# Experts in twos, with the routing weights spread over 64 partitions by DMA from a DRAM table

## The diff under test

The routing weights stay in fp32. Eight tiles of them are turned at once by one transpose, ScalarE copies the result to SBUF, and SyncE stores it, tile by tile, to a DRAM table of 16 x 3168. From there two DMAs for each expert (one for an image) copy one row of 396 weights to 64 partitions each, in a ring of 8 in the SBUF tile KS, which is free by then. The selector matrix, its load, the three-part split, the broadcast matmuls and their copies go. TensorE's order becomes: first layer of two experts, then second layer of the two before them; the first layer writes 4 banks in turn instead of 2. The logits of the second part come ahead of the second group.

```diff
-            wT = sbl("wT", [W3, SEQP], BF16)
-            identb = sbl("identb", [TT, TT], BF16)
...
+            wT = sbl("wT", [P, 2, TT])
...
-            yb, gated, weight = chunks[:, 0:2, :], chunks[:, 2:5, :], chunks[:, 5:7, :]
+            yb, gated = chunks[:, 0:2, :], chunks[:, 2:5, :]
+            RING = CH
+            weight = KS[:, :].rearrange("p (n c) -> p n c", c=CW)
             ob = raw
 
-            s_wc2 = sem("moe_cleared")
+            TURNS = ((0, 0, 8), (4, 8, 12), (12, 12, 20), (20, 20, 28), (24, 28, 32))
+            s_wd = [sem(f"moe_weights_out_{n}") for n in range(len(TURNS))]
+            s_wb = [sem(f"moe_weights_spread_{n}") for n in range(RING)]
+            wd = nc.dram_tensor("moe_weights", (U, NT, TT), F32, kind="Internal").ap()
...
-            STEPS = 22
+            STEPS = 17
...
-            def weight_parts(dve, half):
-
-                for n in range(3):
-                    part = ws3[:, PARTS[half]:PARTS[half + 1], n, :]
-                    then(dve, dve.tensor_copy(part, of(r2, half)))
-                    if n < 2:
-                        then(dve, dve.tensor_tensor(of(r2, half), of(r2, half), part, ALU.subtract))
-                assert taken[0] == (half + 1) * STEPS, taken
-
-            def weights_turned(pe, k):
-
-                if k == 0:
-                    pe.wait_ge(s_wc2, 2)
-                pe.wait_ge(sm["step"], STEPS if k * TPC < PARTS[1] else 2 * STEPS)
-                if k:
-                    pe.wait_ge(sm["wtev"], k)
-                b = banks[7][:, :].bitcast(BF16)
-                parts = ws3[:, :, :, :].rearrange("p t a u -> p (t a u)")
-                for n in range(TPC):
-                    a = (k * TPC + n) * W3
-                    last = pe.transpose(b[:, n * P:n * P + TT], parts[:, a:a + P], identb[:, :])
-                last.then_inc(sm["wt"], 1)
-
-            def weights_stored(act, k):
-                act.wait_ge(sm["wt"], k + 1)
-                b = banks[7][0:W3, :].bitcast(BF16).rearrange("p (n c) -> p n c", c=P)
-                act.activation(wT[:, k * CW:(k + 1) * CW].rearrange("p (n c) -> p n c", c=TT),
-                               b[:, 0:TPC, 0:TT], ACT.Copy).then_inc(sm["wtev"], 1)
+            def weights_turned(pe, n):
+
+                t0, a, b = TURNS[n]
+                pe.wait_ge(sm["step"], STEPS if b <= PARTS[1] else 2 * STEPS)
+                if n:
+                    pe.wait_ge(sm["wtev"], n)
+                pe.transpose(banks[7][:, 0:TT], r2[:, t0:t0 + 8, :], ident[0:TT, 0:TT]).then_inc(sm["wt"], 1)
+
+            def weights_stored(act, n):
+
+                t0, a, b = TURNS[n]
+                act.wait_ge(sm["wt"], n + 1)
+                if n >= 2:
+                    _, a2, b2 = TURNS[n - 2]
+                    act.wait_ge(s_wd[n - 2], 16 * (b2 - a2))
+                r = slice((a - t0) * U, (b - t0) * U)
+                act.activation(wT[r, n % 2, :], banks[7][r, 0:TT], ACT.Copy).then_inc(sm["wtev"], 1)
+
+            def weights_out(sp, n):
+
+                t0, a, b = TURNS[n]
+                sp.wait_ge(sm["wtev"], n + 1)
+                for t in range(a, b):
+                    r = slice((t - t0) * U, (t - t0 + 1) * U)
+                    sp.dma_start(wd[:, t, :], wT[r, n % 2, :]).then_inc(s_wd[n], 16)
+
+            def weights_spread(sp, m):
+
+                k, e = divmod(m, EXP)
+                if e == 0:
+                    for n, (_, a, b) in enumerate(TURNS):
+                        if a < (k + 1) * TPC and k * TPC < b:
+                            sp.wait_ge(s_wd[n], 16 * (b - a))
+                if m >= RING:
+                    sp.wait_ge(sm["gated"], m - RING + 1)
+                for h in range(2):
+                    src = wd[h * EXP + e:h * EXP + e + 1, k * TPC:(k + 1) * TPC, :].rearrange("u t c -> u (t c)")
+                    sp.dma_start(weight[h * C:(h + 1) * C, m % RING, :], src.broadcast_to([C, CW])).then_inc(s_wb[m % RING], 16)
...
-                LAG = 6
-                TURN = 6
-
-                def turning(i):
-
-                    if i == LAG:
-                        return 0
-                    k, u = divmod(i, U)
-                    return k + 1 if u == EXP and k + 1 < CH else None
-
-                def finished(i):
-
-                    k, u = divmod(i - LAG - TURN, U)
-                    return k if u == U - 1 and 0 <= k < CH else None
+                GROUPS, PER = MIXES // 2, EXP // 2
+                UP = (0, 1, 2, 3)
+                TURN_AT = {8: 2, 9: 3, 10: 4}
+
+                def finished(g):
+
+                    k, q = divmod(g - PER - 2, PER)
+                    return k if q == 0 and 0 <= k < CH else None
...
+                    def up(i):
+                        k, u = divmod(i, U)
+                        e, h = divmod(u, 2)
+                        if u == 0:
+                            pe.wait_ge(s_lo, (2 + LAYERS) * CH + k + 1)
+                        if i == 2:
+                            pe.wait_ge(s_rs, 16 * CH)
+                        if i >= 4:
+                            pe.wait_ge(sm["gelu"], i - 3)
+                        exact(pe, banks[UP[i % 4]][:, 0:CW], w1e[:, 0, e * P:(e + 1) * P],
+                              w1e[:, 1, e * P:(e + 1) * P], xs[:, k % 2, h, :]).then_inc(sm["up"], 1)
+
+                    def down(m):
+                        e = m % EXP
+                        pe.wait_ge(sm["gelu"], 2 * m + 2)
+                        if m >= 2:
+                            pe.wait_ge(sm["gated"], m - 1)
+                        for h in range(2):
+                            last = pe.matmul(banks[4 + m % 2][h * C:(h + 1) * C, 0:CW],
+                                             mw[:, MW["w2"] + e * C:MW["w2"] + (e + 1) * C],
+                                             hid[:, (2 * m + h) % 8, :], start=True, stop=True)
+                        last.then_inc(sm["down"], 1)
+
+                    for g in range(GROUPS + PER):
+                        if g in TURN_AT:
+                            weights_turned(pe, TURN_AT[g])
+                        if g == 1:
                             pe.wait_ge(s_xn, 16 * CH)
                             route_logits(pe, 1)
-                        if i < UNITS:
-                            k, u = divmod(i, U)
-                            e, h = divmod(u, 2)
-                            if u == 0:
-                                pe.wait_ge(s_lo, (2 + LAYERS) * CH + k + 1)
-                            if i >= 2:
-                                pe.wait_ge(sm["gelu"], i - 1)
-                            exact(pe, banks[i % 2][:, 0:CW], w1e[:, 0, e * P:(e + 1) * P],
-                                  w1e[:, 1, e * P:(e + 1) * P], xs[:, k % 2, h, :]).then_inc(sm["up"], 1)
-                        g = i - LAG
-                        if 0 <= g < UNITS and g % 2 == 1:
-                            m = g // 2
-                            k, e = divmod(m, EXP)
-                            if m >= 2:
-                                pe.wait_ge(sm["gated"], m - 1)
-                            if e == 0:
-                                pe.wait_ge(sm["wtev"], k + 1)
-                            if m == 0:
-                                pe.wait_ge(s_wc, 1)
-                            pe.matmul(banks[2 + m % 2][:, 0:CW], sel[:, e, :], wT[:, k * CW:(k + 1) * CW],
-                                      start=True, stop=True).then_inc(sm["bc"], 1)
-                            pe.wait_ge(sm["gelu"], g + 1)
-                            for h in range(2):
-                                last = pe.matmul(banks[4 + m % 2][h * C:(h + 1) * C, 0:CW],
-                                                 mw[:, MW["w2"] + e * C:MW["w2"] + (e + 1) * C],
-                                                 hid[:, (g - 1 + h) % 8, :], start=True, stop=True)
-                            last.then_inc(sm["down"], 1)
-                        k = finished(i)
+                        k = finished(g)
                         if k is not None:
                             pe.wait_ge(sm["acc"], (k + 1) * EXP)
+                            if k == 0:
+                                pe.wait_ge(sm["step"], STEPS + 1)
                             if k:
                                 pe.wait_ge(sm["yev"], k)
                             for n in range(TPC):
                                 last = pe.matmul(banks[6][0:TT, n * P:(n + 1) * P], yb[:, k % 2, n * TT:(n + 1) * TT],
                                                  turn[:, :], start=True, stop=True)
                             last.then_inc(sm["yt"], 1)
+                        behind = 1 <= g <= GROUPS
+                        if g < GROUPS:
+                            for u in range(4):
+                                up(4 * g + u)
+                        if g == 0:
+                            weights_turned(pe, 0)
+                            weights_turned(pe, 1)
+                        if behind:
```

(120 more changed lines are left out.)

## What the kernel has to compute

```python
# x: (16 images, 3137 tokens, D = 64), E = 8, K = 2, H = 128
mu = jnp.mean(x, axis=-1, keepdims=True)
var = jnp.mean(jnp.square(x - mu), axis=-1, keepdims=True)
xn = (x - mu) * jax.lax.rsqrt(var + EPS) * gamma + beta
logits = jnp.einsum('bsd,de->bse', xn, Wr) + br
top_vals, top_idx = jax.lax.top_k(logits, K)
w = jax.nn.softmax(top_vals, axis=-1)
w_full = jnp.einsum('bsk,bske->bse', w, jax.nn.one_hot(top_idx, E, dtype=w.dtype))
y = jnp.zeros(x.shape[:-1] + (DOUT,), x.dtype)
for e in range(E):
    h = jax.nn.gelu(jnp.einsum('bsd,dh->bsh', xn, W1[e]) + b1[e], approximate=False)
    y_e = jnp.einsum('bsh,hd->bsd', h, W2[e]) + b2[e]
    y = y + y_e * w_full[..., e, None]
# the result is h + y, with x = layernorm(h)
```

## The kernel as it stood

| | |
|---|---|
| time, median of 3 | 954.74 us (954.4 to 955.01) |
| span of the profiled execution | 953.3 us (cores 949.3 to 953.3) |
| TensorE busy | 881.6 us (92%) |
| VectorE busy | 700.3 us (73%) |
| ScalarE busy | 613.8 us (64%) |
| GpSimd busy | 387.3 us (41%) |
| chain that ended last | PE 73%, DVE 16%, ACT 5%, issue 3%, POOL 2% |
| Gelu of the experts (L1676), x128 | 69.1 us, 588 ns each |
| second layer (L1648), x256 | 58.5 us, 537 ns each |
| weighting (L1724), x64 | 40.2 us, 630 ns each |
| GpSimd's add (L1738), x56 | 57.9 us, 1034 ns each |
| DMA over the span | 10.10 MB, mean 11 GB/s |

### Its profile

How to read it: one execution, slowest core, us unless ns; L and a number is a source line. 1 busy time by engine, 2 the same in 40 slices (tenths; PEclk the granted TensorE clock), 3 DMA queues, 4 the chain that set the end, 5 groups by cost and what they waited for, 6 DMA issues and landing times.

```text
span 953.3 us, 20340 instructions; the slowest of 8 cores (949.3 to 953.3 us)
## 1 busy us (share of the span) xinstructions
PE 881.6 (92%) x7678; PEld 529.7 (56%) x7678; DVE 700.3 (73%) x1304; ACT 613.8 (64%) x1222; POOL 387.3 (41%) x464
## 2 busy tenths in 40 slices
PE   6989999989899999799889899998989988999995
PEld 3446666645466666454755575485567544544542
DVE  4458888987588889868597678669667976675652
ACT  2366666677566666765776667676666775566663
POOL 2078788810787888203420060052015001344443
PEclk9899999999899999999999999999999996899998
DMA  3240000000000000001000000000000000000000
GB/s 74 36 141 2 2 2 2 3 1 1 2 3 2 3 2 2 2 1 55 1 1 1 1 1 1 1 2 0 1 1 1 1 1 1 3 15 9 18 9 17
DMA packets 16982, 10.10 MB, mean 11 GB/s; under 512 B 14965, under 2 KB 15605, under 8 KB 16726
## 3 DMA queue, kind: packets, MB, share of 16 engines
q1 hardware_dynamic: 16494, 8.71, 3.7%
q10 hardware_dynamic: 392, 0.09, 0.0%
HBM read 7.04 MB, written 1.61 MB: 9 GB/s over the span
## 4 chain that ended last, share of the span: by engine, by line
PE 73%; DVE 16%; ACT 5%; issue 3%; POOL 2%; POOLq 0%; ACTq 0%; DVEq 0%
PE bank L736 10%; PE bank L312 7%; PE bank L435 6%; PE bank L1648 5%; PE bank L313 5%; PE bank L744 5%; PE bank L232 4%; PE bank L800 4%; DVE XN L272 3%; PE bank L1206 3%; PE bank L1120 2%; PE bank L1217 2%; PE bank L783 2%; PE bank L805 2%; PE bank L1195 2%
## 5 line engine op out<-in xcount | busy, mean ns | idle before, releaser
L931 POOL TENSOR_TENSOR ssb<-ssb,smax 128x392 f32<-128x392 f32 x128 | 107.9, 843 | 56.5 <-DVE smax L890 56.5
L819 ACT ACTIVATE prob<-ssb 128x392 f32<-128x392 f32 x128 | 69.0, 539 | 94.0 <-POOL ssb L931 91.8
L736 PE MATMUL bank<-kbd,qbd 128*128 128x392 f32 x256 | 120.0, 554 | 3.0 <-issue 3.0
L251 ACT ACTIVATE rs<-bank,rows 128x396 f32<-128x396 f32 (+1 forms) x128 | 74.2, 590 | 55.3 <-PE bank L232 52.1
L926 POOL TENSOR_TENSOR kbd<-ksb,headmask 128x392 f32<-128x392 f32 x128 | 108.4, 848 | 0.9 <-ACT ksb L860 0.9
L232 PE MATMUL bank<-KS,spread 128*128 128x396 f32 (+1 forms) x240 | 99.5, 538 | 8.2 <-ACT KS L245 2.8
L1297 POOL TENSOR_TENSOR qs<-raw,qm 99x512 f32<-99x512 f32 x16 | 17.2, 1075 | 212.4 <-DVE qm L1267 212.4
L904 DVE RECIPROCAL rcp<-bank 128x196 f32<-128x196 f32 x64 | 88.3, 1380 | 17.6 <-PE bank L805 17.1
L1676 ACT ACTIVATE hid<-bank,mv 128x396 f32<-128x396 f32 x128 | 69.1, 588 | 38.3 <-PE bank L313 38.1
L744 PEld LDWEIGHTS bank<-ident,prob 128*128 128x128 f32 x512 | 63.5, 141 | 40.9 <-issue 23.0
L1738 POOL TENSOR_TENSOR pos<-pos 128x396 f32<-128x396 f32 x56 | 57.9, 1034 | 68.6 <-DVE pos L1724 67.9
(11 more groups left out here) (230 smaller groups left out, 1931.4 us busy)
## 6 DMA issues: line engine op xcount, KB each, us to landing
lw<-in_lin_w SPq DMA_DIRECT2D x4, 512.0 KB, 9.8
pos<-in_positions SPq DMA_DIRECT2D x1, 1584.0 KB, 9.9
out<-raw SPq DMA_DIRECT2D x14, 99.0 KB
tw<-in_tok_w SPq DMA_DIRECT2D x2, 512.0 KB, 4.4
rel<-in_rpb_rev SPq DMA_DIRECT2D x49, 3.1 KB, 2.4
mw<-in_moe_w SPq DMA_DIRECT2D x1, 520.0 KB
w1f<-in_moe_w SPq DMA_DIRECT2D x1, 512.0 KB
KS<-in_patches SPq DMA_DIRECT2D x1, 392.0 KB, 5.2
```

The lines of the kernel that those rows point to most:

```text
L251: act.activation(rs[:, (it * CH + k) % RS, 0:width], banks[var_banks[k % NV]][:, 0:width], ACT.Abs_reciprocal_sqrt, bias=eps).then_inc(s_r ...
L736: pe.matmul(banks[1 + i % 2][:, 0:HEADS * WIN], qbd[:, (i // NW) % 2, i % NW, :], kbd[:, i % 4, :, :], start=True, stop=True).then_inc(sa[ ...
L931: pool.tensor_tensor(ssb[:, i % 3, :, :], ssb[:, i % 3, :, :], smax[:, i % 3, :].unsqueeze(2).broadcast_to([P, HEADS, WIN]), ALU.subtract) ...
```

## Timing with the edit

Faster: a run takes 2.3% less time than it did.

The changed kernel takes 933.12 us (931.15 to 933.95), the kernel before 954.57 us beside it; the ratio is 0.9769 (0.9755 to 0.9782), which is 22 us less. Executions in which the cores of a die ran at a lower granted clock are left out of every time and ratio here.

A forecast was written before the change was run, and what follows sets the result against it. TensorE was taken to set the pace in the experts' steady part. 22 us gained there plus 5 at the start make 27 less, minus about 1 for GpSimd's last adds: 929 us, range 918 to 944.

The forecast's parts named there:

- 22 us in the steady part: Experts' stage at full pace: about 50 experts after the first ten each gain 0.45 us, 22 us in all.
- 5 at the start: Start of the experts' stage: tenth weighting near 822 us instead of 829.2; 5 us booked, as TensorE's clock may stay low.
- 1 given back at the end: End of the experts' stage: GpSimd's last two adds take back about 1 us of the gain.
- The size of the step: TensorE's steady part: two experts take 3.1 us, one 1.55 instead of 2.00, without the broadcast matmul and with experts in twos.
- 0.1 us for the first fp32r matmul and 0.1 for the fp32 block: TensorE's switch between matmul kinds: first fp32r takes 0.28 us instead of 0.18, fp32 block about 0.1 more; pairing removes half.
- 131 GB/s of demand against 255 GB/s in a loading stretch: Weight copies in the steady part: 203 KB an expert, 131 GB/s asked against 255 shown; 0.88 us of issue for two.
- the table's serial path: Start of the stage: twelve small stores at 0.44 us an issue, then landing twice, put the first weighting near 807 us.
- the logits of the second part hidden in that wait: Start of the stage: the second half's logits run inside the wait for the table; tenth weighting near 822 us.
- The rival: Experts' weight copies: one short DRAM row read 64 times on all cores runs at 60 GB/s, 3.4 us an expert, about 1040 us; slower overall 0.10.

## Looking back

### Why the prediction was right, and which steps missed

The forecast was 929 us, 25.7 less, from three terms: 22 us in the steady part, 5 at the start, and 1 given back at the end. The measured time is 933.12 us, 22 less, and inside the range.

**The main cause is TensorE's time for one expert in the steady part**, 2.00 us before and 1.55 after at full clock. Its records had no gap before the change, so whatever left its queue came off the end. Two parts make it up: the broadcast matmul that went, and the order in twos. Each was put back alone. The order of one expert at a time brought 4.7 of the 22 us back, at 1.74 us an expert. One unread bf16 matmul an expert, for the last 44 of 64 experts, brought 10.4 back; nobody copied its bank, so this is the price of the matmul and of the break that it makes, not of VectorE's and ScalarE's copies. Both together brought 16.2 back, with 2.02 us an expert.

These sums are too small for the parts, as the late copies told of below vanish behind a slower TensorE. The stretch from the tenth weighting to the last, on core 0, shows the parts alone:

| kernel | tenth to last weighting |
|---|---|
| before | 112.5 us |
| changed | 93.9 us |
| changed, without the copies behind the first 8 experts | 90.6 us |
| changed, one expert at a time | 98.3 us |
| changed, unread matmul from expert 20 on | 105.6 us |
| changed, both of these | 110.0 us |

From 90.6 us the order costs 7.7, the matmul 15.0, and both 19.4. The unread matmul is missing for ten experts of this stretch, at 0.27 us from start to start; with this estimate of 2.7 us the last line comes to 112.7, and the kernel before has 112.5. So its pace is rebuilt from these two parts, and the bank copies that went too had no share in it.

The size of the step was right, its terms less so. It took 3.1 us for two experts, and 3.11 came. But 0.1 us for the first fp32r matmul and 0.1 for the fp32 block give 3.28 (twice 0.92 and 0.82, less 0.2). The trace has 1.63 for the first layers of two experts where twice one is 1.84, and 1.48 for the second layers where it is 1.64: one break less for two experts saves 0.37 us, and not 0.2.

**The term that was missing is the late copies, about 4 us.** The forecast held 131 GB/s of demand against 255 GB/s in a loading stretch, most of whose bytes came in rows of 4 KB, and 0.88 us of issue for two copies, and booked nothing. The issue of two took 1.28 us. The windows of the changed kernel show what came, from 853 to 864 us (the last figures are the clock, the DMA share and GB/s):

```profile
853.00:864.00 11.00, 11.00 (x61) 1.00 0.78 158
```

This was a stretch in which the ring of 8 had run empty, so SyncE issued one copy behind the other: 99 KB each 0.64 us, which is the 158 GB/s, at 78% of the DMA engines' time. Two are wanted each 1.55, so little is over to catch up with. The ring had run empty because 20 stores to the table go through the same queue between 832 and 845 us. Then single copies came late on top: one issue held SyncE for 3.97 us from 861.27 on, and the copy for which VectorE waited until 866.18 had been issued at 858.72, 7.4 us before it landed. Over this chunk that makes 0.84 us an issue. With the copies cut to half their width and the same number of issues the kernel was 4.1 us faster, and with copies for the first 8 experts alone 4.5 us. So the bytes of each copy hold it, through the late ones, and this is all that the copies cost. What makes a copy late stays open: from 864 to 866 us, before it landed, the core moved only 10 GB/s. The Trainium skill (DMA: Bandwidth & Descriptors, Latency and other measured facts) gives the access to HBM as 0.2 us on average and 2 us at high load. The landing times point the same way: 3.5 us for these copies in the median, while the 3 KB loads at the head of the kernel take 2.5; no run here tells latency from rate.

**The first weighting came where it was forecast, and that was luck.** The step said that the table's serial path, twelve stores at 0.44 us an issue and two landings, would put the first weighting near 807 us, 3.8 behind the kernel before, with the logits of the second part hidden in that wait. It came at 806.97, but VectorE's wait was ended there by TensorE, not by a copy. Counted from the last step of the first routing on core 0 (started at 797.03 before and 794.30 after) the first weighting came 6.2 us behind it before and 12.7 after, which is 6.5 more and not 3.8. With the logits moved behind the fourth second layer a copy ended the wait, 10.0 behind: the table path does cost the 3.8 us, and the logits, which the forecast counted as hidden, the other 2.7. That the routing before them ended 2.7 us earlier in this execution made up for it. In the changed kernel the logits are one row of TensorE's timeline:

```profile
795.77 6.73 PE L1477 MATMUL bank<-mw,XN 128*99 128x16 f32 x40
```

In the kernel before the same 40 matmuls took 3.81 us:

```profile
807.80 3.81 PE L1480 MATMUL bank<-mw,XN 128*99 128x16 f32 x40
```

The windows (time, busy time of each engine, clock, DMA share, GB/s) give the reason: in the changed kernel a granted clock of 0.50, which is 1.2 GHz, behind more than 4 us in which TensorE waited for the routing.

```profile
796.00:800.00 4.00, 4.00 (x26) 4.00 (x26) 0.60 (x2) 0.25 (x1) 0.00 (x0) 0.50 0.07 13
```

The kernel before has 0.90 from 808 to 812, where its logits run. The Trainium skill (TensorE: Matmul & The Clock Gate, What's actually happening) says that the throttled state is the default and activity releases it. The trace agrees that the clock falls after the idle time, and comes back to 0.98 from 808 on.

**The gain of the start** was booked as 5 us. By the tenth weighting it is 6.1 on core 0 (829.19 to 823.12) and 4.7 as a mean of the eight cores. Of this 2.7 and 1.4 us stood already where the first routing ended; whether the change has a part in that no run tells. The rest is 3.3 us on core 0 and as the mean. Neither of the two parts of the main cause makes it: with both undone the tenth weighting starts 28.9 us behind the first routing as a mean of the cores, where the changed kernel has 28.3 and the kernel before 31.6. With the logits late it is 28.8 on core 0, as in the changed kernel, but up to 33.1 on three cores of eight, where they ran at half clock; these made that kernel's time about 2.5 us longer, with an interval that reaches nothing. So the early logits count for the slowest cores alone.

What is left lies behind the begin of VectorE's second routing chain. It begins later than before, 17.0 us behind the first routing instead of 14.6, but the tenth weighting then comes after 11.8 us instead of 17.5. In the kernel before VectorE copies three banks in this stretch (0.57 us each) and waits for TensorE, which has two banks for the first layer instead of four. And the clock has a share that the forecast did not look at: behind its logits TensorE of the kernel before went on at a granted clock of 0.50,

```profile
812.00:816.00 4.00, 4.00 (x12) 1.98 (x11) 3.21 (x7) 1.57 (x3) 0.00 (x0) 0.50 0.00 0
```

and two experts took 6.9 us from 811.45 to 818.33, where two take 4.0 at full clock; the changed kernel has 1.00 from 812 on. On core 5 of the kernel before, whose clock was higher there (1.00, 0.63 and 0.94 in the three windows of 4 us from 804 on, core 4 has 0.76, 0.50 and 0.89), the tenth weighting came 29.9 us behind the first routing, on the other seven 31.4 to 32.2. The traces fit all three reasons: behind the first part of the chain the changed kernel has the fourth to sixth weighting done from 814.49 to 816.87, and the kernel before from 815.29 to 821.14. How the 3.3 us divide among them was not tried.

**The end** gives 0.8 us back, where 1 was booked. The last two weightings now stand close together, and GpSimd's last adds follow at their own pace:

```profile
916.35 1.29 DVE L1721 SCALAR_TENSOR_TENSOR pos<-bank,mv,KS 128x396 f32<-128x396 f32 x2 [0.46 <-POOL pos L1735]
```

```profile
915.30 4.51 POOL L1735 TENSOR_TENSOR pos<-pos 128x396 f32<-128x396 f32 x4 [0.93 <-DVE pos L1721]
```

So the sum was 22 + 5 - 1, and core 0 shows 18.6 + 6.1 - 0.8. The mean of the eight cores shows 20.3 + 4.7 - 0.8. Without the late copies the steady stretch would have gained 21.9 us on core 0 (112.5 to 90.6), so the term of 22 was right in itself, and what was put at nothing is what the copies hold: 3.3 us on core 0, 1.6 as the mean, and 4.5 in the time, that of the slowest core. This is also why the time falls by 22 us and core 0 by 24: the cores of the changed kernel lie between 924.9 and 929.1 us, and with copies for the first 8 experts alone the mean of their spans falls by 1.9 us and the time by 4.5.

**The rival** that copies reading one row 64 times run at 60 GB/s did not come true: core 0 moved 110 to 176 GB/s in most stretches of 4 us, while all eight cores ran the same program.

### What to carry to other kernels

Where an engine's records follow each other without a gap, count its time from start to start, the switches between kinds of matmul at both of their ends among it: that gives 1.55 us an expert here, where 0.1 us for each end that the forecast named gives 1.64. A prefetch ring needs spare rate and not only depth; compare what is asked with what one queue issues (here two copies each 1.28 us against 1.55 wanted), count everything that goes through the same queue ahead of it, and allow for single copies that land 7 us behind their issue. When an operation moves into a wait, look at the clock that it will find there. And to compare two executions early in a stage, count from a common instruction on the same core: here the same step started up to 4 us apart on the cores. The Trainium skill (DMA: Bandwidth & Descriptors, Rules for kernel authors) holds that two transfers to halves of the partitions are better one over 128; that would halve the 128 issues here, but no run tried it; half the width with as many issues won back nearly all that the copies cost.

### What was not expected of the hardware

- An issue of one 64-row copy takes SyncE 0.64 us (16 in 10.18) even when nothing holds it back, the stores of the output 0.50 (2 in 1.01), and the 6 KB stores to the table 0.45 (12 in 5.41). Two copies an expert are 1.3 of 1.55 us.
- A change of the kind of matmul costs TensorE about 0.1 us on each side: first-layer matmuls start 0.18 us apart and the first two 0.28, and eight second-layer instructions take 1.48 us in one block against 2 x 0.82 in two.
- Forty small matmuls of 16 columns, issued without a gap from 795.77 to 802.3, all ran at a granted clock of 0.50, and so did the group behind them until about 808.
- A single DMA issue can hold SyncE for up to 4.0 us and a 99 KB copy can land 7.4 us behind its issue, while the core's DMA engines are 5% busy (864 to 866 us); with half the bytes the longest issue on any core was 2.2 us.
